# The down projection of the layer-0 experts with the activations stationary instead of the weights

## What was changed

The down projection takes `e_h` as the stationary operand and the down weights as the moving one. Each piece of rows gets two matmuls that accumulate its rows of output directly in PSUM, six in all. The feature-major sum `pSum`, its copy `e_sum` and the three transposes are gone. `pO` has two buffers instead of one. `out` is called for expert r-1 in step r, where it was r-2; `store` is still called for r-2 and still stands behind `load_dn` in SyncE's order.

```diff
-    pX, pSum, pO = (k.ps[4], k.ps[7]), k.ps[5], k.ps[6]
+    pX, pO = (k.ps[4], k.ps[7]), (k.ps[5], k.ps[6])
...
             def store(x):
                 if x:
                     e, half, q = x
-                    sp.wait_ge(s.out_sb, e + 2)
+                    sp.wait_ge(s.out_sb, e + 3)
...
-            for sem in (s.sum_copied, s.out_sb) + stored:
+            v.sem_inc(s.out_sb, 2)
+            for sem in stored:
                 v.sem_inc(sem, 1)
...
-            def sum_copy(x):
-                if x:
-                    act.wait_ge(blocks.h_free, x[0] * 2 + 6)
-                    act.activation(e_.sum[:], pSum[:, 0:CAP], ACT.Copy).then_inc(s.sum_copied, 1)
-
             def out(x):
                 if x:
                     e, half, q = x
-                    act.wait_ge(s.sum_turned, e + 1)
+                    act.wait_ge(blocks.h_free, e * 2 + 6)
                     act.wait_ge(stored[q], half * 32 + 1)
-                    act.activation(e_.out[q][0:RT, 0:2, :], pO[0:RT, 0:2 * P].rearrange("p (r d) -> p r d", d=P), ACT.Copy)
-                    act.activation(e_.out[q][0:ROWS[2], 2, :], pO[0:ROWS[2], 2 * P:3 * P], ACT.Copy)
+                    act.activation(e_.out[q][0:RT, 0:2, :], pO[q][0:RT, 0:2 * P].rearrange("p (r d) -> p r d", d=P), ACT.Copy)
+                    act.activation(e_.out[q][0:ROWS[2], 2, :], pO[q][0:ROWS[2], 2 * P:3 * P], ACT.Copy)
                     act.drain().then_inc(s.out_sb, 1)
...
-                out(expert(i, r - 2))
-                sum_copy(expert(i, r - 1))
+                out(expert(i, r - 1))
...
                     pe.wait_ge(raw_dn[q], half * 16 + 16)
-                    pe.wait_ge(s.sum_copied, e + 1)
-                    for n in range(2):
-                        pe.wait_ge(blocks.h_ready, e * 2 + n + 1)
-                        pe.matmul(pSum[:, 0:CAP], e_.raw_dn[q][:, n * P:(n + 1) * P], e_.h[2 * q + n][:],
-                                  start=n == 0, stop=n == 1).then_inc(blocks.h_free, 1)
-
-            def turn_back(x):
-                if x:
-                    e = x[0]
-                    pe.wait_ge(s.sum_copied, e + 2)
                     pe.wait_ge(s.out_sb, e + 1)
+                    pe.wait_ge(blocks.h_ready, e * 2 + 2)
                     for j, m in enumerate(ROWS):
-                        last = pe.transpose(pO[0:m, j * P:(j + 1) * P], e_.sum[:, starts[j]:starts[j] + m], k.ident)
-                    last.then_inc(s.sum_turned, 1)
+                        for n in range(2):
+                            last = pe.matmul(pO[q][0:m, j * P:(j + 1) * P], e_.h[2 * q + n][:, starts[j]:starts[j] + m],
+                                             e_.raw_dn[q][:, n * P:(n + 1) * P], start=n == 0, stop=n == 1)
+                    last.then_inc(blocks.h_free, 2)
...
-                turn_back(expert(i, r - 2))
                 down(expert(i, r - 1))
```

More of the change, by code:

```diff
@@ L757, in layer0_experts @@
     s = Names(**{n: k.sem("ex_" + n) for n in (
-        "gu0", "gu1", "dn0", "dn1", "rows0", "rows1", "gu_free", "rows_free", "gu_hi", "gu_lo", "turned", "x_hi", "x_lo", "sum_copied", "sum_turned", "out_sb", "stored0", "stored1")})
+        "gu0", "gu1", "dn0", "dn1", "rows0", "rows1", "gu_free", "rows_free", "gu_hi", "gu_lo", "turned", "x_hi", "x_lo", "out_sb", "stored0", "stored1")})
     raw_gu, raw_dn, rows, stored = (s.gu0, s.gu1), (s.dn0, s.dn1), (s.rows0, s.rows1), (s.stored0, s.stored1)
@@ L1104, in layer0_experts_all @@
         e.xh, e.xl = two("xh", [P, CAP], F32R), two("xl", [P, CAP], F32R)
-        e.out, e.sum = two("out", [P, 3, P]), sb("e_sum", [P, CAP], c=ex)
+        e.out = two("out", [P, 3, P])
         e.h = [sb(f"e_h{i}", [P, CAP], c=ex) for i in range(4)]
```

## The computation

```python
# buf: (32, 320, 128); wg, wu: (32, 128, 256); wd: (32, 256, 128)
h = jax.nn.silu(jnp.einsum('ecd,edh->ech', buf, wg)) * jnp.einsum('ecd,edh->ech', buf, wu)
out_e = jnp.einsum('ech,ehd->ecd', h, wd)
```

## Baseline

| | |
|---|---|
| profiled execution, own time | 1190.92 us |
| its span | 1189.1 us |
| PE busy | 905.6 us (76%) |
| DVE / ACT / POOL busy | 670.4 / 411.7 / 192.1 us |
| down matmuls (L935), first and last start | 292.5 and 411.5 us |
| mean granted TensorE clock | 0.84 |

### Profiler output for the unedited kernel

The page is one execution under the profiler, slowest core; times in us unless marked ns, Lnnn a source line. Parts: engine busy times, 40 slices in busy tenths (PEclk is TensorE's granted clock), DMA queues, the critical chain, the costliest instruction groups (busy, mean ns, idle before and its releaser), DMA issues. The chain is left out here.

```text
span 1189.1 us, 14219 instructions
## 1 busy us (share of the span) xinstructions
PE 905.6 (76%) x4166; PEld 630.9 (53%) x4167; DVE 670.4 (56%) x1607; ACT 411.7 (35%) x821; POOL 192.1 (16%) x269
## 2 busy tenths in 40 slices
PE   2666610994999806988885877699999898989998
PEld 1555510553888603655563555455666565656665
DVE  2444476542555343567545655576666667656555
ACT  1222200222666503544542243334233443342222
POOL 0122105770000064352001001110000011000000
PEclk9666555555999955889896999899999999999999
DMA  7100002674666432475232000000000000000000
GB/s 274 34 9 0 0 12 100 194 237 132 188 190 189 125 102 78 123 203 162 86 99 108 1 10 10 9 10 1 1 1 10 1 10 18 1 9 1 9 1 9
DMA packets 85759, 81.84 MB, mean 69 GB/s; under 512 B 9995, under 2 KB 66115, under 8 KB 85444
## 3 DMA queue, kind: packets, MB, share of 16 engines
q1 hardware_dynamic: 81604, 72.73, 20.3%
q0 software_dynamic: 4096, 8.40, 2.4%
HBM read 52.69 MB, written 24.20 MB: 65 GB/s over the span
## 5 line engine op out<-in xcount | busy, mean ns | idle before, releaser
L1366 ACT ACTIVATE s<-ps 128x512 f32<-128x512 f32 x180 | 107.2, 596 | 289.8 <-PE ps L144 289.8
L1308 PE MATMUL ps<-h,d 128*128 128x512 f32 x360 | 187.0, 601 | 4.1 <-ACT sum_b L1389 3.5
L1412 DVE TENSOR_TENSOR h<-s,ps 128x512 f32<-128x512 f32 x180 | 122.9, 683 | 106.0 <-ACT s L1366 98.5
L1417 DVE TENSOR_TENSOR h<-h,ps 128x512 f32<-128x512 f32 (+1 forms) x160 | 109.9, 687 | 16.5 <-PE ps L1287 1.2
L1308 PEld LDWEIGHTS ps<-h,d 128*128 128x128 f32 x360 | 68.7, 192 | 23.2 <-ACT sum_b L1389 4.8
L1287 PE MATMUL ps<-wT,selh 128*128 128x512 f32 x97 | 71.4, 736 | 6.4 <-DVE h L1417 6.3
L747 POOL DMA_INDIRECT slot_in<-xn_all,r_dest x64 | 64.2, 1004 | 53.5 <-DVE r_dest L675 34.3
L209 POOL TENSOR_TENSOR ve<-mv,eps 128x4 f32<-128x4 f32 x24 | 4.7, 198 | 414.9 <-DVE mv L203 414.8
L1716 DVE TENSOR_REDUCE hl<-ps 128x4 fp32r<-128x512 f32 x64 | 44.0, 688 | 41.7 <-PE ps L1826 39.7
L220 ACT ACTIVATE xn<-x,nb,rs 128x128 f32<-128x128 f32 x96 | 39.4, 482 | 67.4 <-POOL nb L214 67.4
L1790 ACT ACTIVATE s<-ps 128x512 f32<-128x512 f32 x64 | 38.2, 597 | 65.8 <-PE ps L1840 64.7
(11 more groups left out here) (395 smaller groups left out, 2099.0 us busy)
## 6 DMA issues: line engine op xcount, KB each, us to landing
e_rgu<-in_w SPq DMA_DIRECT2D x32, 256.0 KB, 2.7
slot_in<-zero SPq DMA_DIRECT2D x16, 320.0 KB, 4.0
l_keys<-k SPq DMA_DIRECT2D x16, 256.0 KB, 2.5
l_values<-v9k SPq DMA_DIRECT2D x4, 1024.0 KB, 5.7
e_rdn<-in_w SPq DMA_DIRECT2D x32, 128.0 KB, 2.5
kd<-l_keys SPq DMA_DIRECT2D x64, 64.0 KB
d<-l_values SPq DMA_DIRECT2D x16, 256.0 KB, 3.4
qd<-q SPq DMA_DIRECT2D x64, 64.0 KB, 2.4
```

What stands on the lines that cost most here:

```text
L1308: pe.matmul(out[:], w[0:m, n * P:(n + 1) * P], k.h[p % line.SLOTS_H][0:m, :], start=first, stop=last, skip_group_check=True).then_inc(line ...
L1366: self.eng.activation(k.s[g][0:m, :], k.gu[g][0][0:m, :], ACT.Silu).then_inc(line.silu, 1)
L1412: v.tensor_tensor(hid, k.s[g][0:m, :], k.gu[g][1][0:m, :], ALU.mult).then_inc(line.gu_free, 1)
L1417: scaled = v.tensor_tensor(hid, hid, k.ps[5][0:m, :], ALU.mult)
```

## A guess before measuring

The prediction took a loop through four engines, not TensorE alone, as the bound. The loop adds 83 us, to 1272 us, or 122 us at half clock, to 1312 us; it expected a mixture, 1290 us, range 1262 to 1325.

## Measured

New time over old: 1.089, so slower.

The changed kernel takes 1298.62 us (median of four runs, 1291.23 to 1300.07) against 1188.76 us before (median of four): 1.089 times as long, with a 95% interval of 1.083 to 1.096. The profiled execution took 1298.9 us, its span is 1297.1 us.

What follows compares the result with a forecast made beforehand.

Steps and rivals of the forecast that it cites:

- the clock's share: Expert stage: TensorE partly at half clock, `down` 1.4 us longer; 122 us added instead of 83, a mixture expected.
- The mechanism: Expert stage: `out(e)` waits for the store of e-2, issued behind `load_dn(e+2)`, which waits for `down(e)`; slower by over 1%: 0.94.
- The length of the loop: Expert stage: 3.5 us from `down`'s end to landing, 1.8 for `out`, Silu and product, 1.5 for `down`; 6.8 us.
- The number of steps: Expert stage: experts 2 to 29 pay the longer loop, 28 x (6.8 - 3.84) = 83 us.
- TensorE's own part: Down projection: twelve matmul records take about 1.5 us against 1.24 us for four wide ones plus three transposes; small change.
- The strongest way to the other side: Expert stage: store of e-2 landed when `out(e)` is reached, SyncE's issuing sets the pace; about 1184 us, no separate chance.

## Review

### Why the prediction was right, but for the clock's share

It forecast 1290 us (1262 to 1325) and a chance of 0.94 for slower; measured were 1298.6 us against 1188.8, 1.089 times as long (1.083 to 1.096). The mechanism was right; the nearness of the total owes something to chance, as a share of the clock put 9 us too high and 15 us that weren't foreseen partly cancel.

**The main cause** is a closed loop through the store of the output. `out(e)` was moved one step earlier, directly behind `down(e)`; the store of expert e-2, whose landing `out(e)` awaits because there are two `e_out` buffers, stayed behind a load in SyncE's order that itself waits for `down(e)`. So every step runs down, load issue, store issue, landing, `out`, Silu, product, down, one after the other. ScalarE's wait for stores went from 20.7 to 134.4 us, and the time from the first to the last down matmul from 119.0 to 211.2 us. It is shown from three sides. With `out` put back one step, the new matmuls kept, that stretch is 117.8 us; with the store issued first in SyncE's step and `out` left early it is 119.8 us; and the old kernel with nothing but its store one step later takes 207.7 us there and 1282 us in all.

**The length of the loop** was predicted from rows of before as 3.5 us from the end of `down` to landing, 1.8 to the end of the product, and 1.5 for `down`: 6.8 us. Measured in the changed kernel's timeline: 3.4, 1.7 (from 363.39 to 365.12) and 0.1 more to the start of `down`, and 1.56 at 2.4 GHz; 6.79 us from one `out` to the next. The Trainium skill, "DMA: Bandwidth & Descriptors", section "Rules for kernel authors", advises to issue a DMA early and to wait on its semaphore late, so that its fixed time overlaps with work. Here the trace agrees: the same store, landing 2.0 to 2.3 us after its issue (medians) in all profiles, left the stretch at 117 to 120 us where a step lay between it and its wait, and cost 3.3 us a step (92.2 us over 28 steps) where none did.

**The number of steps** that pay was given as 28; the trace has 28 waits of `out` for a store.

**TensorE's own part**: twelve matmul records were put at 1.5 us in place of 1.24 us and the transposes, so about even. The prediction's own row, 1.11 us for eight and 0.12 us for each further one, gives 1.6 us, not 1.5. They took 1.47 to 1.56 us at full clock, as long as three transposes and four wide records took together before (355.63 to 357.19 us), and with the stall removed the stretch is 117.8 and 119.8 us against 117.2 and 119.0 before. Sparing the copy and the transposes gained nothing that shows. The Trainium skill, "TensorE: Matmul & The Clock Gate", section "Step-by-step: what each phase is for", says that TensorE pulls a weight load ahead of matmuls still in flight. By that rule twelve loads for four need not cost, and the trace agrees: a record follows the last after (1.56 - 0.27) / 11 = 0.12 us, though a load takes 0.18 us, and the twelve loads of one `down` lie in 1.35 us beside the matmuls' 1.56.

**The step that was mis-sized is the clock's share.** The prediction had 83 us with TensorE at 2.4 GHz throughout and 122 at 1.2, and took some 101 as a mixture, all of it in the stage. The stretch from the first to the last down matmul grew by 92.2 us: 211.2 us at a mean granted clock of 0.85, so that the low clock added 9 us and not 18. The steps show the same: the 28 that pay took 199.0 us, 7.11 each, while three in a row with every `down` at 2.4 GHz took 6.78 each, and 28 x 0.33 is 9 us. Only 8 of the 32 `down`s took over 2.5 us, and 17 at most 1.56. A step whose `down` took 2.87 us was about 1 us longer (7.74 from 372.10). The gate and up matmuls behind that `down` ended at 377.1 us, 0.9 us before the store let `out` start: they run in the shadow of the store. For its mixture the prediction also pointed to slices of the page of before in which TensorE was 50 to 60% busy and the clock 0.9. There is none: of the seven slices with a 5 or 6 for TensorE one has 0.8 and the others 0.5 or 0.6.

**What the prediction hadn't at all** is 15.2 us behind the stage, where no code was changed. Without them the total would have been 1283 us. A second profile of the changed kernel had 781.0 us there instead of 792.8, and took 1285.4 us in all; the kernel before had 777.6 and 776.5. The stall isn't the cause: the old kernel with the stall put in had 777.4 us. In the five profiles of kernels with the new body, stall or not, these stages took 3 to 16 us more than in the three with the old one, though partly on another chip. Beside the kernel before on one chip, the two variants without the stall are 0.7% and 0.5% slower (intervals 0.3 to 1.1% and 0.1 to 0.8%). The cause wasn't found. In the profiles the longest rest has the lowest granted clock (0.88 against 0.90), but what moves the clock there was not tried, and two runs of the kernel before at the same mean clock of 0.835 took 1187.6 and 1198.9 us.

The strongest way to the other side, that the store would have landed when `out` is reached, is what happens when the store is issued first in SyncE's step: `out` then waits for a store 3 times, 3.1 us in all. The kernel then takes 1198.5 us beside 1193.2 for the kernel before, not the 1184 us put down for it, and the pace stays at 3.86 us an expert (119.8 us for 31 steps).

### What to carry to other kernels

When a consumer is moved a step earlier, the release of its output buffer has to be followed as well: which store frees it, at which place of the issuing queue that store stands, and what the queue waits for ahead of it. An in-order queue ties a store to every wait in front of it, so the same store can cost next to nothing while a whole step lies between it and the wait for it, and a full landing in every step once none does. Count for each loop through several engines how many steps it spans; here the one whose number fell from two to one became the new pace.

### What was not expected of the hardware

TensorE's granted clock differs between executions of the same kernel, in stages far from the change: in the stretch from 240 to 500 us behind the last down matmul it was 0.92 in one and 0.96 in the other, and the unchanged stages took 792.8 and 781.0 us. These two may have run on different chips, but 19 runs of the kernel before on one chip also took from 1187.6 to 1198.9 us. A difference of under 1% between two kernels can't be put down to an edit by a single pair of profiles; the stage that holds the edit has to be timed by itself.
